# A one-core graph-attention kernel: paired edge stores and fetches, tables loaded by 112 rows, two buffers of means, another order of ScalarE's edge work, and running sums by four scans

## The diff under test

- `G` grows from three block buffers to four, two pairs. The gathers of two blocks are followed by one store to `ends`, and one fetch from `edge_rows` brings the rows of two blocks, so there are 25 of each where there were 49. The store of a pair is issued in the middle of the next block's gathers. The edge steps wait for the pair's store.
- The index tables are loaded in parts of 112 and 15 rows in place of 127, and the gathers by `src` wait for the `src` table alone. The first node rows are loaded ahead of `dsti` and the constants, and VectorE places the weights after its first node work.
- `nmean` has two buffers, so that VectorE waits for the ReLUs of two steps back.
- ScalarE's work of an edge step stands in another order.
- The scan over 1024 elements per partition is four scans over 256 each.

```diff
-        GR = 3
-        G = [sb(f"G{i}", [P, XT, C]) for i in range(GR)]
+        GR = 4
+        G = sb("G", [P, GR * XT, C])
...
-        nmean = sb("nmean", [P, XT])
+        nmean = [sb(f"nmean{i}", [P, XT]) for i in range(2)]
...
-            def load_ends(b, par, first=False):
-                sp.wait_ge(ends_stored, 16 * b + 16)
+            def load_ends(b, par, pair, first=False):
+                sp.wait_ge(ends_stored, 16 * pair + 16)
...
+            def table_rows(table, first, values, listed):
+                rows_pt = values[0:PF * EPP].rearrange("(p t) -> p t", t=EPP)
+                for a, z in ((0, ECUT), (ECUT, PF)):
+                    sp.dma_start(table[a:z, first:first + EPP], rows_pt[a:z]).then_inc(listed, 16)
+                sp.dma_start(table[PF:P, first:first + EL],
+                             values[PF * EPP:E].rearrange("(p t) -> p t", p=1)).then_inc(listed, 16)
+
             sp.wait_ge(pads_set, 1)
-            for table, values in ((srci, src), (dstg, dst)):
-                sp.dma_start(table[0:PF, 0:EPP], values[0:PF * EPP].rearrange("(p t) -> p t", t=EPP))\
-                  .then_inc(ends_listed, 16)
-                sp.dma_start(table[PF:P, 0:EL], values[PF * EPP:E].rearrange("(p t) -> p t", p=1))\
-                  .then_inc(ends_listed, 16)
-            sp.dma_start(dsti[0:PF, 1:EPP + 1], dst[0:PF * EPP].rearrange("(p t) -> p t", t=EPP))\
-              .then_inc(tables_in, 16)
-            sp.dma_start(dsti[PF:P, 1:EL + 1], dst[PF * EPP:E].rearrange("(p t) -> p t", p=1))\
-              .then_inc(tables_in, 16)
+            table_rows(srci, 0, src, srcs_listed)
+            table_rows(dstg, 0, dst, dsts_listed)
+            load_nodes(0)
...
+            sp.wait_ge(pads_set, 2)
+            table_rows(dsti, 1, dst, tables_in)
             dst_pt = dst[0:PF * EPP].rearrange("(p t) -> p t", t=EPP)
             with nc.allow_non_contiguous_dma(reason="one element per partition, once"):
-                sp.dma_start(dsti[1:P, 0:1], dst_pt[:, EPP - 1:EPP]).then_inc(tables_in, 16)
-                sp.dma_start(dsti[0:PF - 1, EPP + 1:EPP + 2], dst_pt[1:PF, 0:1])\
-                  .then_inc(tables_in, 16)
+                for a, z in ((0, ECUT), (ECUT, PF)):
+                    sp.dma_start(dsti[a + 1:z + 1, 0:1], dst_pt[a:z, EPP - 1:EPP])\
+                      .then_inc(tables_in, 16)
+                for a, z in ((0, ECUT), (ECUT, PF - 1)):
+                    sp.dma_start(dsti[a:z, EPP + 1:EPP + 2], dst_pt[a + 1:z + 1, 0:1])\
+                      .then_inc(tables_in, 16)
                 sp.dma_start(dsti[PF - 1:PF, EPP + 1:EPP + 2],
                              dst[PF * EPP:PF * EPP + 1].rearrange("(p t) -> p t", p=1))\
                   .then_inc(tables_in, 16)
-            load_nodes(0)
...
+            NP = (B + 1) // 2
+
             def gather_block(b):
-                g = b % GR
-                if b >= GR:
-                    pool.wait_ge(ends_stored, 16 * (b - GR + 1))
                 for t in range(XT):
                     table, j = (srci, b * ET + t) if t < ET else (dstg, b * ET + t - ET)
+                    if b == 0 and t == 0:
+                        pool.wait_ge(srcs_listed, 3 * 16)
+                    if b == 0 and t == ET:
+                        pool.wait_ge(dsts_listed, 3 * 16)
+                    if b % 2 == 0 and t == ET and b:
+                        keep_pair(b // 2 - 1)
                     pool.indirect_dma_start(
-                        G[g][:, t, :], None, x,
+                        G[:, b % GR * XT + t, :], None, x,
                         bass.IndirectOffsetOnAxis(ap=table[:, j:j + 1], axis=0))\
-                        .then_inc(gathered[g], 16)
-
-            def keep_block(b):
-                g = b % GR
-                pool.wait_ge(gathered[g], 16 * XT * (b // GR + 1))
-                if b:
-                    pool.wait_ge(ends_stored, 16 * b)
-                pool.dma_start(ends[:, b * XT:(b + 1) * XT, :], G[g][:, :, :])\
+                        .then_inc(gathered[b // 2 % 2], 16)
+
+            def keep_pair(p):
+                a, z = 2 * p, min(2 * p + 2, B)
+                listed = sum(min(2 * q + 2, B) - 2 * q for q in range(p % 2, p + 1, 2))
+                pool.wait_ge(gathered[p % 2], 16 * XT * listed)
+                if p:
+                    pool.wait_ge(ends_stored, 16 * p)
+                g = a % GR * XT
+                pool.dma_start(ends[:, a * XT:z * XT, :], G[:, g:g + (z - a) * XT, :])\
                     .then_inc(ends_stored, 16)
 
-            pool.wait_ge(ends_listed, 4 * 16)
-            gather_block(0)
-            for b in range(1, B):
+            for b in range(B):
+                if b >= GR and b % 2 == 0:
+                    pool.wait_ge(ends_stored, 16 * (b // 2 - 1))
                 gather_block(b)
-                keep_block(b - 1)
-            keep_block(B - 1)
+            keep_pair(NP - 1)
...
+            def pairs_size(p):
+                return min(2 * p + 2, B) - 2 * p
+
+            def fetch_rows(p):
+                g, n = p % GR, pairs_size(p)
+                pool.wait_ge(rows_stored, 16 * (2 * p + n))
+                if p >= GR:
+                    pool.wait_ge(scattered[g], 16 * 2 * ET * (p // GR))
+                pool.dma_start(G[:, g * XT:g * XT + n * ET, :],
+                               edge_rows[:, 2 * p * ET:(2 * p + n) * ET, :]).then_inc(rows_in[g], 16)
+
+            def scatter_rows(p):
+                g = p % GR
+                pool.wait_ge(rows_in[g], 16 * (p // GR + 1))
+                for t in range(pairs_size(p) * ET):
+                    j = 2 * p * ET + t
                     pool.indirect_dma_start(
                         out, bass.IndirectOffsetOnAxis(ap=scati[:, j:j + 1], axis=0),
-                        G[g][:, t, :], None, bounds_check=last_row, oob_is_err=False)\
+                        G[:, g * XT + t, :], None, bounds_check=last_row, oob_is_err=False)\
                         .then_inc(scattered[g], 16)
 
             fetch_rows(0)
-            for b in range(1, B - 1):
-                fetch_rows(b)
-                scatter_block(b - 1)
+            for p in range(1, NP - 1):
+                fetch_rows(p)
+                scatter_rows(p - 1)
 
             pool.wait_ge(state_stored[0], 16 * (B // 2 + 1))
             pool.wait_ge(state_stored[1], 16 * (B // 2))
@@ -541,15 +556,15 @@
             pool.indirect_dma_start(xf[:, :], None, x,
                                     bass.IndirectOffsetOnAxis(ap=dstg[:, 0:1], axis=0))\
                 .then_inc(f_in, 16)
-            fetch_rows(B - 1)
-            scatter_block(B - 2)
-            scatter_block(B - 1)
+            scatter_rows(NP - 2)
+            fetch_rows(NP - 1)
+            scatter_rows(NP - 1)
...
-                                         bias=nmean[:, a + t:a + t + 1])
+                                         bias=nmean[par][:, a + t:a + t + 1])
...
             def step(s, par, whole=True):
-                b = s + 2
-                nxt = whole or b < B
-                if whole or 0 <= s < B:
+                def has(b):
+                    return whole or 0 <= b < B
+
+                if has(s):
                     spread(s)
-                if whole or s + 3 < B:
+                if has(s - 2):
+                    mlp(s - 2)
+                if has(s + 1):
+                    queries(s + 1, 1)
+                if has(s + 2):
+                    relus(s + 2, par, 1)
+                if has(s):
+                    turned_sums(s)
+                if whole or -2 <= s <= B:
+                    roots(s, par, whole)
+                if has(s + 3):
                     relus(s + 3, 1 - par, 0)
-                if whole or 0 <= s < B:
-                    turned_sums(s)
-                if whole or s > -3:
-                    roots(s, par, whole)
-                    if nxt:
-                        for h in range(2):
-                            turned_ends(b, h)
-                if whole or 0 <= s + 1 < B:
+                if has(s + 2):
+                    turned_dst(s + 2, 0)
+                    turned_src(s + 2, 0)
+                if has(s + 1):
                     exps(s + 1)
-                if whole or s >= 1:
+                if has(s + 2):
+                    turned_dst(s + 2, 1)
+                if has(s - 1):
                     turned(s - 1)
-                if nxt and (whole or s > -3):
-                    for h in range(2):
-                        queries(b, h)
-                if whole or s >= 1:
-                    mlp(s - 1)
-                if whole or s + 3 < B:
-                    relus(s + 3, 1 - par, 1)
-
-            step(-3, 1, whole=False)
-            for s in range(-2, 2):
+                if has(s + 2):
+                    queries(s + 2, 0)
+                    turned_src(s + 2, 1)
...
-            dve.memset(dsti[:, :], N)
-            dve.memset(dstg[:, :], 0)
-            dve.memset(srci[:, :], 0).then_inc(pads_set, 1)
```

(147 more changed lines are left out.)

2 lines of the change are left out of this document (1 added, 1 removed).

## The computation

```python
h = jnp.maximum(_layernorm(x, axis=-1), 0.0)          # LayerNorm and ReLU of every node
# the layer, with input h:
residual = x
hn = _layernorm(x, ln1_g, ln1_b)
q, k, v = hn @ Wq + bq, hn @ Wk + bk, hn @ Wv + bv     # reshaped to (n, HEADS, C)
e = edge_attr @ We
alpha = jnp.sum(q[tgt] * (k[src] + e), axis=-1) / math.sqrt(C)
ex = jnp.exp(alpha - segment_max(alpha, tgt)[tgt])
a = ex / (segment_sum(ex, tgt)[tgt] + 1e-08)
agg = segment_sum(a[:, :, None] * (v[src] + e), tgt)
out = agg @ Wp + bp + residual
o = gelu(_layernorm(out, ln2_g, ln2_b) @ W1 + b1) @ W2 + b2
return x + (o + out)                                   # outer x + layer(h)
```

## The kernel as it stood

| | before |
|---|---|
| median of 3 runs | 1688.87 us (1684.63 to 1691.91) |
| the profiled execution: time, span | 1694.05 us, 1692.3 us |
| busy share of the span: PE, DVE, ACT, POOL | 75%, 79%, 67%, 76% |
| chain that ended last, by engine | POOL 73%, issue 23%, DMA 2%, DVE 1% |
| chain, by line | gathers L485 47%, scatters L524 22%, stores L495 2%, fetches L516 1% |
| scatters L524, 392 of them | 424.5 us busy, mean 1083 ns; 121.2 us idle before them |
| first gather, first scatter, last instruction of POOL start at | 21.41, 1101.50, 1682.96 us |
| first and last scan of L1267 start at | 598.6, 1608.6 us |

### Profiler output for the unedited kernel

One profiled execution on the slowest core, in us unless ns is written; L12 is line 12 of the kernel. 1 busy time (PEld: TensorE's weight loads), 2 busy tenths in 40 slices (PEclk: granted clock), 3 DMA queues, 4 the chain that ended last, 5 costly groups with the idle time before them and its releaser, 6 DMA issues.

```text
span 1692.3 us, 26860 instructions
## 1 busy us (share of the span) xinstructions
PE 1262.5 (75%) x6932; PEld 1014.2 (60%) x6932; DVE 1337.6 (79%) x4686; ACT 1127.5 (67%) x2805; POOL 1286.0 (76%) x1287
## 2 busy tenths in 40 slices
PE   0177877778787788888888888888888888887831
PEld 0144444444455677777777777777777777776720
DVE  2699999999998488778787877887877778878723
ACT  0388777788776566667777776667766767777621
POOL 4777777777777777777777777677777777777774
PEclk9999999998999777778787877778877888889875
DMA  2546555566555344444444444433333333333221
GB/s 56 123 118 181 154 151 150 156 161 181 151 135 155 91 119 128 118 129 130 130 129 129 127 119 129 137 125 116 123 122 116 122 117 121 121 116 108 88 78 30
DMA packets 105179, 210.99 MB, mean 125 GB/s; under 512 B 29226, under 2 KB 41487, under 8 KB 101987
## 3 DMA queue, kind: packets, MB, share of 16 engines
q1 hardware_dynamic: 56296, 136.41, 26.1%
q0 software_dynamic: 48816, 73.87, 16.8%
HBM read 110.55 MB, written 103.51 MB: 126 GB/s over the span
## 4 chain that ended last, share of the span: by engine, by line
POOL 73%; issue 23%; DMA 2%; DVE 1%; PE 0%; SPq 0%; ACT 0%; POOLq 0%; ACTq 0%; DVEq 0%
POOL G L485 47%; POOL out L524 22%; POOL ends L495 2%; POOL G L516 1%; DMA dstg<-in_dst 1%; DMA ends<-G 1%; DMA out<-G,scati 1%; DMA xf<-in_x,dstg 0%; DMA G<-edge_rows 0%; SPq L382 0%; PE v_ps L785 0%; ACT L954 0%; DVE DX L1353 0%; DVE frec L1354 0%; POOL DX L537 0%
## 5 line engine op out<-in xcount | busy, mean ns | idle before, releaser
L524 POOL DMA_INDIRECT out<-G,scati x392 | 424.5, 1083 | 121.2 <-issue 117.8
L485 POOL DMA_INDIRECT G<-in_x,srci x392 | 400.9, 1023 | 138.1 <-issue 118.7
L485 POOL DMA_INDIRECT G<-in_x,dstg x392 | 399.2, 1018 | 119.5 <-issue 119.5
L806 ACT ACTIVATE DO<-DX,dnm 128x64 f32<-128x64 f32 x800 | 195.6, 334 | 0.0
L734 PEld LDWEIGHTS res_ps<-wp,DO 128*128 128x128 f32 x784 | 167.1, 316 | 12.1 <-ACT DO L907 6.3
L734 PE MATMUL res_ps<-wp,DO 128*128 128x64 f32 x784 | 164.6, 400 | 0.2
L1056 DVE SCALAR_TENSOR_TENSOR DO<-DO,drs,bp_b 128x64 f32<-128x64 f32 x800 | 164.1, 279 | 0.0
L724 PE MATMUL tp<-ident,rec 128*128 128x128 f32 x196 | 44.2, 363 | 156.9 <-DVE rec L1267 156.9
L851 ACT ACTIVATE DO<-tp 65x512 f32<-65x512 f32 x98 | 58.1, 593 | 107.0 <-PE tp L583 106.9
L724 PEld LDWEIGHTS tp<-ident,rec 128*128 128x128 f32 x196 | 29.2, 202 | 166.1 <-issue 155.2
L1267 DVE TENSOR_TENSOR_SCAN rec<-factors,hid 128x1024 f32<-128x1024 f32 x49 | 112.3, 2292 | 16.4 <-ACT factors L867 9.8
(11 more groups left out here) (279 smaller groups left out, 3301.0 us busy)
## 6 DMA issues: line engine op xcount, KB each, us to landing
states<-rec SPq DMA_DIRECT2D x49, 528.0 KB
ends<-G POOLq DMA_DIRECT2D x49, 512.0 KB
X<-ends SPq DMA_DIRECT2D x49, 512.0 KB, 4.0
DX<-in_x SPq DMA_DIRECT2D x48, 512.0 KB, 6.9
out<-OUTS SPq DMA_DIRECT2D x96, 256.0 KB
XD<-ends SPq DMA_DIRECT2D x49, 256.0 KB, 3.1
edge_rows<-OUTE SPq DMA_DIRECT2D x49, 256.0 KB, 2.1
G<-edge_rows POOLq DMA_DIRECT2D x49, 256.0 KB, 3.0
```

Of the source, the lines that this page charges most:

```text
L485: pool.indirect_dma_start(G[g][:, t, :], None, x, bass.IndirectOffsetOnAxis(ap=table[:, j:j + 1], axis=0))\
L524: pool.indirect_dma_start(out, bass.IndirectOffsetOnAxis(ap=scati[:, j:j + 1], axis=0), G[g][:, t, :], None, bounds_check=last_row, oob_is ...
L806: ins = act.activation(DO[d % DR][:, t, :], DX[d % DR][:, t, :], ACT.Relu, bias=dnm[d % 2][:, t:t + 1])
```

## Expected

POOL's sum was taken to bound the kernel, with the edge steps keeping up: 1692 less 93 us (15 start, 43 stores and fetches, 35 scans) gives 1599, the edge path 1600; forecast a little above, 1607 us, range 1580 to 1645.

## On the chip

The kernel now needs 6.1% less time.

| | before | after |
|---|---|---|
| median | 1687.19 us (4 runs, 1684.63 to 1691.91) | 1584.52 us (4 runs, 1580.39 to 1587.69) |
| the profiled execution: time, span | 1694.05 us, 1692.3 us | 1585.53 us, 1583.8 us |
| first gather, last instruction of POOL start at | 21.41, 1682.96 us | 4.69, 1571.99 us |
| first and last edge step's scan start at | 598.6, 1608.6 us | 561.6, 1415.6 us |

The ratio is 0.9387, 95% interval 0.9355 to 0.9419: 6.1% faster. The forecast was 1607 us.

The account below looks back on a forecast made before the run.

Parts of the forecast that it names:

- What bounds the kernel: POOL's gathers and scatters set the end; the edge steps run behind, about 21.04 us apart, finishing shortly before the last scatters.
- The start: POOL's first gather waits 19.0 us for the tables; with 112 rows and `src` alone, about 15 us come back.
- 24 fewer stores and fetches: On POOL, a store costs 0.58 us and a fetch 0.60, each with a 0.3 us pause; 24 fewer of each give 43 us.
- the pause of 0.3 us that I added to each DMA: On POOL, each store or fetch saved was taken to save a pause of 0.3 us besides its own 0.58 or 0.60.
- Four scans: Four short VectorE scans let POOL in between, saving 0.7 us at each of 49 scans, 35 us.
- The loss of 1.4 us a scan: POOL loses about 1.4 us at each 2.29 us scan; a gather meeting one takes 2.97 us against a mean of 1.02.
- the half that I took as lasting: Four short scans were put at recovering only half of POOL's loss of about 1.4 us a scan.
- Edge steps: Removing VectorE's ReLU wait and part of its exponential wait saves 1.7 us a step: 19.3 us, 78 us over 46 steps.
- The sum: POOL's gains from tables, stores and fetches, and scans total 93 us; POOL alone would end at 1599 us.
- The 8 us added: Forecast set a little above POOL's 1599 us, at 1607, because the edge path ends level at 1600 and any shortfall shows.
- The way to slower: If edge steps gain nothing, the last full pair's fetch waits for step 47's rows: 1698 us; slower had chance 0.02.

## Review

### Why the prediction was right, and where its sizes were not

The forecast was 1607 us, in a range from 1580 to 1645, and the kernel took 1584.5 us. The main cause: GpSimd's (POOL's) own chain of indirect DMAs, which is 96% of the critical chain before and after, became about 111 us shorter, and the edge steps became fast enough that it never waits for their rows. More than half of it comes from the four short scans. With the long scan put back alone the kernel takes 1651.6 us instead of 1584.5, 67 us more.

- **What bounds the kernel.** The prediction said that POOL sets the end and that the edge steps run close behind it. Right, and both halves count. With POOL's gains kept and the edge steps as before (one buffer of means, ScalarE's old order), the kernel took 1675.9 us in the median (one of four runs 1651.4), with 95 us of waits for stored rows. With the four scans given to the kernel before, it took 1689.6 us, no difference (ratio 0.9992, 0.9971 to 1.0013), as such waits (56.5 us in the profiled execution) took the place of the 63.8 us saved.
- **The start, 15 us forecast.** The first gather starts at 4.69 us instead of 21.41, 16.7 us earlier; no run undid this alone, so what part of it comes from waiting for `src` alone stays open. From 10 to 21 us, while the tables of 127 rows came in, the DMA engines moved 24 GB/s at a share of 0.07, about one engine of 16; with 112 rows, in the kernel after, the first two tables came in at 125 to 376 GB/s in most slices from 2.8 to 3.8 us. The Trainium skill's page "DMA: Bandwidth & Descriptors", section "Why a DMA increments its semaphore by 16 and not by 1", says that the number of engines a DMA runs on is the largest up to 16 that divides the outer dimension of both its sides, so one for 127 and 16 for 112. The traces agree: 0.07 is close to 1 in 16.
- **24 fewer stores and fetches, 43 us forecast.** Too much: the traces give 33.1 us with the waits, and the kernel with a store and a fetch for each block put back is 27.6 us slower, 7.5 us of which is the last scatter's wait. The failed step is the pause of 0.3 us that I added to each DMA. A direct DMA starts where the indirect one before it ends, and the pause behind it is one that the next indirect DMA has in any case, so the price is the 0.58 to 0.60 us of the DMA itself and some 5 us of waits in all.
- **Four scans, 35 us forecast.** This term was too small, and it is the step that failed most. The loss of 1.4 us a scan was right (69 us over 49); the half that I took as lasting was not. By the traces, indirect DMAs that overlap a scan were longer than the others by about 69 us in all before (83 of them, 1.81 us on average against 0.98) and by 13 us after (128 of them, 1.08 us against 0.98): a fifth stayed, and the 56 us between them are nearly all of the 57.6 us by which the indirect DMAs got shorter. An indirect DMA that starts during a scan ends 0.75 to 0.80 us after that scan instruction does, so cutting the instruction cuts the hold to the remainder of one piece, and between pieces it gets through. As it takes 0.94 us by itself, it loses only what is left of its piece less about 0.2 us, an estimate from these figures: at most 0.5 us with a piece of 0.67 us, and the longest took 1.44 us. Even two scans of 512 elements keep nearly all of it: 1593.7 us.
- **Edge steps, 19.3 us and 1.7 us less each forecast.** They take 17.79 us, 3.25 us less. I took only part of the two waits as removable, 1.7 us where the 2.31 us of the first alone, less 0.2 us for three more scans, come to more; both went (107.2 us to 6.0 and 68.9 us to 2.5 over 49 steps). With the second buffer of means taken away again a step takes 20.16 us and the kernel 1622.1 us, with 46.7 us of waits for stored rows, so the new order of ScalarE alone would not have kept the rows ahead. The edge work also begins 37 us earlier (first scan at 561.6 instead of 598.6 us), where 20 us were forecast; the first node rows are asked for at 4.17 us instead of 29.72. All this puts the edge work 140 us ahead of the end, and so POOL's sum alone decides.
- **The sum.** 93 us were forecast for POOL. The traces show 108.5 us between the spans: 10 us too many for stores and fetches, 23 us too few for the scans, 2 us too few for the start, and 7.5 us for the last scatter, a term that the prediction did not have. It stores the rows of segments that cross partitions, which VectorE makes at the end from what two gathers bring; with pairs, 24 scatters and no longer 16 stand between these gathers and the last scatter, and hide VectorE's work. With single blocks put back that wait was 7.8 us again, though the edge steps were done early. Longer pauses and the end take 6 us back. The 8 us added, from 1599 to 1607, because the two chains would be level were not needed, as they are 140 us apart. The time of 1584.5 us is near the low end of the range, and it is luck that the term for stores and fetches erred the other way: with its right size the forecast would have been 10 us farther off.
- **The way to slower.** It said that with unchanged edge steps the fetch of the last full pair would hold POOL to 1698 us. The run of that kind took 1675.9 us; the wait was there, and the earlier start, left out of the 1698, explains the difference: the first scan began at 563.8 us, not 598.6, and with steps of 21.3 us the last one began at 1586.4 us, not 1608.6.

### What to carry to other kernels

When an engine's instructions fill the critical chain, look in its timeline for the ones much longer than their group's mean and at what the other engines run at that moment: here one long VectorE instruction in 21 us, off the chain by itself, cost 4% of the kernel, and cutting it into pieces, two or four, gave nearly all of it back at 0.05 or 0.16 us a step. When two chains race, price both before and after each part of a change: a part that frees the leading chain is worth nothing on its own if the other is level (1689.6 us), and everything once the other is out of the way (67 us). A saved instruction is worth its own duration, not that plus the pause its neighbours keep.

### What the runs showed of the hardware

- An indirect DMA of GpSimd that starts while VectorE runs a scan with both inputs in SBUF does not finish until 0.75 to 0.80 us after the end of that scan instruction: so did 48 of the 49 that started during one in the kernel before, with scans of 2.29 us. The 34 that were already under way when the scan began took 0.97 us on average. Undisturbed, a gather takes 0.94 us and a scatter 0.97.
- Between two back-to-back scans GpSimd gets through. The indirect DMAs that overlap a scan took 1.08 us on average with four pieces, 1.14 with two and 1.86 with one.
- It is not the length of VectorE's instruction alone, and it is not the scan alone. In the kernel before, 55 indirect DMAs started during a `tensor_tensor` of 0.68 us with both inputs in SBUF (`HB`, `z2e`) and more than 0.25 us before its end: they took 1.09 to 1.44 us, 1.32 on average, and ended 0.81 to 0.85 us after it. The 67 that started in the same way during one of 1.09 us whose input `v_ps` lies in PSUM, the memory of the matmuls' results, took 0.96 us, and the 16 during a `tensor_reduce` of 1.22 us, with one input, took 0.97. Kernel before, the first case, then the second (two instructions in one line):

```profile
1012.24 0.68 DVE L1163 TENSOR_TENSOR HB<-aug_d,rs 128x512 f32<-128x512 f32 x1
...
1012.31 1.42 POOL L485 DMA_INDIRECT G<-in_x,dstg  x1 [0.30 <-issue]
```

```profile
930.28 2.02 DVE L1247 TENSOR_TENSOR hid<-v_ps,share 128x512 f32<-128x512 f32 x2
...
930.52 0.94 POOL L485 DMA_INDIRECT G<-in_x,srci  x1 [0.30 <-issue]
```

- TensorE's granted clock rose as a side effect of the shorter edge steps. The windows of the edge part, before, then after, then with the edge steps undone, show 0.81, 0.95 and 0.82 of full speed in the column behind POOL, means between the clock's two levels of 1.2 and 2.4 GHz:

```profile
625.00:1085.00 460.00, 381.00 (x2286) 339.15 (x2286) 364.88 (x1182) 322.81 (x747) 362.09 (x341) 0.81 0.42 124
```

```profile
600.00:1050.00 450.00, 387.48 (x2672) 324.20 (x2671) 432.48 (x1459) 366.89 (x879) 340.28 (x347) 0.95 0.48 147
```

```profile
1000.00:1580.00 580.00, 475.15 (x2862) 420.94 (x2860) 461.52 (x1538) 400.60 (x919) 373.95 (x378) 0.82 0.34 114
```

PE is busy 83% of the first stretch and 86% of the second. How much of the step's 3.25 us came from the faster matmuls and how much from the removed waits, the runs do not separate; nor do they say why one of the four runs with the edge steps undone had the higher clock and was 24 us faster.
